# Two row blocks of the gated FFN's weights at a time: seven block products in place of eight

**Profile.** One profiled execution on the slowest core, in us unless ns is written; L12 is line 12 of the kernel. 1 busy time (PEld: TensorE's weight loads), 2 busy tenths in 40 slices (PEclk: granted clock), 3 DMA queues, 4 the chain that ended last, 5 costly groups with the idle time before them and its releaser, 6 DMA issues.

```text
span 1319.9 us, 18689 instructions; the slowest of 8 cores (1317.2 to 1319.9 us)
## 1 busy us (share of the span) xinstructions
PE 1266.7 (96%) x6824; PEld 616.7 (47%) x6824; DVE 838.8 (64%) x1205; ACT 450.4 (34%) x552; POOL 79.1 (6%) x150
## 2 busy tenths in 40 slices
PE   4999999999978999899999999999999999999995
PEld 1444566665655444344444444444444444444442
DVE  0221466777776556877777676676794388585863
ACT  0031487877888554133323223220010400000014
POOL 4000000000000000000100000000001000000000
PEclk9999999999999999999999999999999999999998
DMA  9999999999899999799998888885453855444426
GB/s 156 178 252 291 315 272 269 278 268 273 241 274 301 333 344 333 255 336 339 335 300 274 272 257 256 269 263 178 155 180 108 299 192 183 152 146 152 131 101 230
DMA packets 47761, 321.52 MB, mean 244 GB/s; under 512 B 5296, under 2 KB 5552, under 8 KB 11824
## 3 DMA queue, kind: packets, MB, share of 16 engines
q1 hardware_dynamic: 26640, 188.12, 44.4%
q0 software_dynamic: 21024, 132.13, 35.8%
HBM read 324.42 MB, written 16.78 MB: 259 GB/s over the span
## 4 chain that ended last, share of the span: by engine, by line
PE 82%; DMA 11%; DVE 3%; ACT 2%; issue 1%; POOL 1%; ACTq 0%; DVEq 0%; SPq 0%; POOLq 0%
PE ps L681 35%; PE ps L738 22%; PE ps L569 8%; DMA ST<-w_sb 7%; PE ps L597 5%; PE ps L619 5%; DMA X<-xT 4%; PE ps L554 3%; PE ps L544 3%; ACT PT L779 1%; ACT ST L763 1%; PE ps L666 1%; DVE QNE L946 0%; ACT XB L805 0%; DVE QNX L946 0%
## 5 line engine op out<-in xcount | busy, mean ns | idle before, releaser
L681 PE MATMUL ps<-XT,QNL 128*128 128x512 bf16 x1984 | 428.5, 379 | 0.0
L681 PEld LDWEIGHTS ps<-XT,QNL 128*128 128x128 bf16 x1984 | 194.1, 98 | 233.9
L738 PE MATMUL ps<-W2Q,G 128*128 128x512 bf16 x1376 | 297.5, 379 | 0.8 <-DVE G L1150 0.6
L738 PEld LDWEIGHTS ps<-W2Q,G 128*128 128x128 bf16 x1376 | 134.5, 98 | 163.6 <-issue 1.8
L779 ACT ACTIVATE PT<-ps 128x768 bf16<-128x768 f32 (+3 forms) x176 | 148.8, 867 | 79.9 <-PE ps L597 77.8
L946 DVE SCALAR_TENSOR_TENSOR QNL<-ST,SM,QNL 128x1024 bf16<-128x1024 f32 x124 | 159.3, 1285 | 13.6 <-DVE QNL L944 0.9
L569 PE MATMUL ps<-X,WQ 128*128 128x512 bf16 x512 | 130.2, 379 | 0.6 <-DVE SM L983 0.5
L763 ACT ACTIVATE ST<-ST 128x1024 f32<-128x1024 f32 (+1 forms) x79 | 108.1, 1369 | 60.8 <-DMA ST<-w_sb 60.8
L849 ACT ACTIVATE SIL<-ps,SM 128x512 f32<-128x512 f32 x52 | 35.8, 688 | 270.3 <-PE ps L681 270.3
L946 DVE SCALAR_TENSOR_TENSOR W2Q<-W2F,SM,W2Q 128x1024 bf16<-128x1024 f32 x88 | 110.9, 1260 | 9.5 <-DVE W2Q L944 0.5
L876 ACT ACTIVATE W2F<-W2F 128x2048 f32<-128x2048 f32 (+1 forms) x44 | 82.1, 1867 | 85.4 <-DMA W2F<-w_sb 85.4
(11 more groups left out here) (72 smaller groups left out, 850.5 us busy)
## 6 DMA issues: line engine op xcount, KB each, us to landing
ST<-w_sb SPq DMA_DIRECT2D x167, 1024.0 KB, 10.7
W2F<-w_sb POOLq DMA_DIRECT2D x80, 1024.0 KB, 9.3
X<-xT POOLq DMA_DIRECT2D x16, 512.0 KB, 49.9
WQ<-wq_sb POOLq DMA_DIRECT2D x16, 512.0 KB, 12.0
XR<-xq POOLq DMA_DIRECT2D x8, 1024.0 KB, 33.3
x1spill<-XR POOLq DMA_DIRECT2D x8, 1024.0 KB, 13.6
out<-X SPq DMA_DIRECT2D x7, 1024.0 KB, 4.0
W2F<-w_sb POOLq DMA_DIRECT2D x8, 768.0 KB, 7.5
```

The source lines that it names most:

```text
L681: mm = e.matmul(bank(b), qn(k)[:, ec * 128:(ec + 1) * 128], XT[:, ec * 1024 + hf * 512:ec * 1024 + (hf + 1) * 512], start=(ec == 0), stop= ...
L738: return e.matmul(bank(t), G[hc][:, t * 128:(t + 1) * 128], W2Q[j % 5][:, hl * 512:(hl + 1) * 512], start=(hc == 0), stop=(hc == NHC - 1))
```

**Timings so far.**

- median of 3 runs: 1320.82 us (1320.11 to 1496.72)
- profiled execution's own time: 1321.54 us
- its span (slowest core; all cores): 1319.9 us (1317.2 to 1319.9)
- PE busy: 1266.7 us (96%), 6824 matmuls
- DVE, ACT busy: 838.8 us (64%), 450.4 us (34%)
- DMA: 321.52 MB, mean 244 GB/s
- chain that ended last: PE 82%, DMA 11%, DVE 3%, ACT 2%

**Reference program.**

```python
x = layernorm(x + attention(x))            # x 4 x 2048 x 2048; 16 heads, 4 kv groups, causal
q(w) = clip(round(w / mean|w|), -1, 1) * mean|w|        # each weight becomes -s, 0 or s
h1 = x @ q(w1).T ; h3 = x @ q(w3).T        # w1, w3: 5461 x 2048
x = layernorm(x + (silu(h1) * h3) @ q(w2).T)            # w2: 2048 x 5461
```

**Patch.** The first 19 blocks of w1 and the first 3 of w3 stay as they were. The other 64 blocks are taken as 32 pairs ("quads"): 8 pairs of w3, then 12 of w1 and of w3 in turn. The two blocks, cut at half the features, form a 2x2 matrix of blocks (128 x 1024 each), and x, cut at half the features and half the tokens, another. Their product is made by seven block products of 8 matmuls each: three weight operands are used as they are, four are sums or differences (made by VectorE per quad); four of the x operands are differences (made by VectorE once; the last replaces a quarter of `XT`), three are quarters of `XT`. The results are put together in four PSUM banks and two SBUF tiles by five sums on VectorE and a copy on ScalarE. The tile is made ternary in another way: ScalarE scales it and rounds to int32, VectorE clips it to -1..1 (for some tiles ScalarE takes the sign instead, or VectorE does both steps). The 44 tiles of w2 go through up to five buffers in place of three. Four of the residual's slots, not two, are written behind the last tile for w3's mean.

```diff
+    ND = 3
+    QUAD = [("w3", i, i + 1) for i in range(ND, NF, 2)]
+    QUAD += [(wn, i, i + 1) for i in range(NF, NHC, 2) for wn in ("w1", "w3")]
...
-    SPL_LATE = (4, 5)
+    SPL_LATE = (7, 4, 5, 6)
...
+    ABS_N = {-1: 1, 0: 1, 1: 2, 2: 1, 3: 2, 4: 1, 5: 2, 6: 2, 7: 2, 23: 1, 24: 1, 26: 1}
+    for q in range(8, 23):
+        ABS_N[q] = 1 if q % 2 else 3 if q % 4 == 0 else 2
...
# TensorE
+        def product(q, m, i, a, x, first):
+            for k_ in range(8):
+                mm = e.matmul(bank(q_bank(q, i)), OPA[q % 2][a][:, k_ * 128:(k_ + 1) * 128], x(k_),
+                              start=(first and k_ == 0), stop=(k_ == 7), skip_group_check=True)
+            mm.then_inc(pm.up(), 1)
...
+            product(q, M1, 0, 0, quarter(0, 0), True)
+            w.wait_ge(sop, 4 * q + 2)
...
+            product(q, M6, 1, 5, summed(XS2), True)
+            wait_bank_of_pair(w, q, 2)
+            product(q, M5, 2, 4, summed(XS1), True)
...
+            product(q, M7, 3, 2, summed(XS3), True)
+            w.wait_ge(cp, q + 1)
+            product(q, M2, 0, 1, quarter(1, 0), False)
...
+            w.wait_ge(sop, 4 * q + 4)
+            w.wait_ge(po, po_no(q, V_))
+            product(q, M3, 2, 6, quarter(1, 1), False)
...
+            w.wait_ge(po, po_no(q, C22))
+            product(q, M4, 3, 3, quarter(0, 1), False)
# ScalarE
+        for q in range(NQ):
+            if q + 1 < NQ:
+                round_second(q + 1)
+            copy_m1(q)
+            if q and QUAD[q - 1][0] == "w1":
+                silu_in_place(q - 1, SIL[2], C21)
+            if QUAD[q][0] == "w3":
+                if q + 1 < NQ and t1_on_act(q + 1):
+                    first_tile(q + 1)
+                abs_w2(q, 0, 9)
...
# VectorE (clip: max with -1, min with 1; s_op: one sum of weight operands; result: one of the five sums)
+        for q in range(NQ):
+            w3 = QUAD[q][0] == "w3"
+            if q:
+                result(q - 1, C21)
+                if QUAD[q - 1][0] == "w3":
+                    gate_q(q - 1, G21)
+                s_op(q, 3)
+            if 0 < q < NQ - 1:
+                clip_second(q + 1)
+            if q == 0:
+                sum_x(XS3, 1, 1, 0, 1, 6)
+            result(q, P_)
...
+                s_op(q, 4)
+            result(q, V_)
...
+            if q + 1 < NQ:
+                s_op(q + 1, 1)
+            result(q, C22)
+            if w3:
+                gate_q(q, G22)
+            if q + 1 < NQ:
+                if not t1_on_act(q + 1):
+                    first_tile(q + 1)
+                s_op(q + 1, 2)
+            else:
+                quant_w2(0)
+            if w3:
+                gate_q(q, G11)
+            result(q, C12)
+            if w3:
+                gate_q(q, G12)
```

More of the change, by code:

```diff
@@ L193, in _build_nc @@
                + [("w3", i) for i in range(KEEP)])
-    WT = ([("w1", i) for i in range(NF)] + [("w3", i) for i in range(NF)]
-          + [(w, i) for i in range(NF, NHC) for w in ("w1", "w3")])
+    ND = 3
+    QUAD = [("w3", i, i + 1) for i in range(ND, NF, 2)]
+    QUAD += [(wn, i, i + 1) for i in range(NF, NHC, 2) for wn in ("w1", "w3")]
+    NQ = len(QUAD)
+    WT = [("w1", i) for i in range(NF)] + [("w3", i) for i in range(ND)]
     WK_OF = {t: k for k, t in enumerate(WT)}
-    NWT = len(WT)
+    WP = [(q, two) for q in range(1, NQ) for two in (True, False)]
     PRE = 8
@@ L204, in _build_nc @@
     NE = len(SPQ)
-    SPQ += [("w", k) for k in range(NF + KEEP, NWT)]
+    SPQ += [("p", m) for m in range(len(WP))]
     SLOT = [n % 5 if n < NE else (n - NE) % 3 for n in range(len(SPQ))]
@@ L211, in _build_nc, with load_of, t1_on_act, t1_no @@
         LOAD[("w", NF + i)] = LOAD[("a", NAB - KEEP + i)]
+    def load_of(q, two):
+        return LOAD[("p", WP.index((q, two)))] if q else LOAD[("w", NF + ND + two)]
+    def t1_on_act(q):
+        return q <= 8 or q % 2 == 0
+    def t1_no(q):
+        return len([1 for p in range(q + 1) if t1_on_act(p) == t1_on_act(q)])
+    def n3(q):
+        return len([1 for p in range(q) if QUAD[p][0] == "w3"])
+    def n1(q):
+        return len([1 for p in range(q) if QUAD[p][0] == "w1"])
     def act_steps(h):
@@ L322, in gate_no, with gates_of, pm_no, po_no @@
         return 2 * hc + hf
-    def wait_bank_of_unit(w, n, b, gen):
[L326 to L331, removed]
+    def gates_of(hc):
+        return 2 * hc + 2 if hc < ND else 2 * ND + 4 * ((hc - ND) // 2 + 1)
+    GT_ALL = 2 * NHC
+    M1, M6, M5, M7, M2, M3, M4 = range(1, 8)
+    P_, V_, C22, C12, C21 = range(1, 6)
+    G22, G11, G12, G21 = range(1, 5)
+    S22, S11, S12, S21 = range(1, 5)
+    def pm_no(q, m=7):
+        return 7 * q + m
+    def po_no(q, p):
+        return 5 * q + p
+    def gq_no(q, g):
+        return 2 * ND + 4 * n3(q) + g
+    def sq_no(q, i):
+        return 2 * NF + 4 * n1(q) + i
+    def q_bank(q, i):
+        return (2 + 4 * (q % 2) + i) % 8
+    def tmp0(q):
+        wn, h1, h2 = QUAD[q]
+        if wn == "w1":
+            return SIL[2]
+        return TG[h1 + 2] if q < 8 else TG[41] if q < NQ - 1 else TL[0]
+    def tmp1(q):
+        wn, h1, h2 = QUAD[q]
+        if wn == "w1":
+            return SIL[3]
+        return TG[h2 + 2] if q < 8 else TG[42] if q < NQ - 1 else TL[1]
+    def wait_bank_of_unit(w, n, b, gen):
         m = n - 1
@@ L353, in wait_bank_of_unit, with wait_bank_of_pair @@
             w.wait_ge(gt, gate_no(hc, hf) + 1)
+    def wait_bank_of_pair(w, q, i):
+        b = q_bank(q, i)
+        if q >= 2:
+            if i == 0:
+                if QUAD[q - 2][0] == "w1":
+                    w.wait_ge(si, sq_no(q - 2, S11))
+                else:
+                    w.wait_ge(gt, gq_no(q - 2, G11))
+            else:
+                w.wait_ge(po, po_no(q - 2, (None, P_, C12, C21)[i]))
+            if i == 1 and q == NQ - 2:
+                w.wait_ge(sf, 3)
+            return
+        n = FU_ALL - 1
+        while unit_bank(n) != b and n >= 2 * NF:
+            n -= 1
+        if n >= 2 * NF:
+            w.wait_ge(gt, gate_no(*UNIT_OF[n][1:]) + 1)
+        elif b == (2 * NF + 5) % 8:
+            w.wait_ge(sf, 2)
+        else:
+            while unit_bank(n) != b:
+                n -= 1
+            w.wait_ge(si, sil_no(*UNIT_OF[n][1:]) + 1)
     TRB = [(0, 1), (4, 7), (2, 3), (0, 1), (0, 1), (2, 3), (0, 1), (2, 3)]
     def sil_of(hc, hf):
-        return SILF[2 * hc + hf] if hc < NSF else SIL[(2 * hc + hf) % 4]
-    def qn_at(k):
-        return k % 7 if k < NF + KEEP else 7 + (k - NF - KEEP) % 4
+        if hc < NSF:
+            return SILF[2 * hc + hf]
+        return SIL[(2 * hc + hf) % 4 if hc < NF else (2 * (hc - NF) + hf) % 4]
     def qn(k):
-        return (QNE + QNX + QNL)[qn_at(k)]
+        return QNE[k % 4]
     def qn_no(k):
@@ L428, in sp_pass @@
                 was, j = SPQ[before[-1]]
-                if was == "a" and j >= NAB - KEEP:
+                if was == "p":
+                    q, two = WP[j]
+                    if two:
+                        w.wait_ge(t2, q + 1)
+                    else:
+                        w.wait_ge(sg if t1_on_act(q) else t1, t1_no(q))
+                elif was == "a" and j >= NAB - KEEP:
                     w.wait_ge(qn_s, qn_no(NF + j - (NAB - KEEP)))
@@ L703, in pe_pass, with quarter, summed @@
         scale_mm(1, b)
[L704 to L707, removed]
+        for hc in range(ND):
             for hf in range(2):
                 unit("w3", hc, hf)
[L710 to L717, removed]
+        def quarter(eh, th):
+            return lambda k_: xt3[:, eh * 8 + k_, th * 512:(th + 1) * 512]
+        def summed(t):
+            return lambda k_: t[:, k_ * 512:(k_ + 1) * 512]
+        def product(q, m, i, a, x, first):
+            assert pm.now() == pm_no(q, m) - 1
+            for k_ in range(8):
[3 more added lines that the diff above has]
+        for q in range(NQ):
+            wait_bank_of_pair(w, q, 0)
+            w.wait_ge(sg if t1_on_act(q) else t1, t1_no(q))
+            product(q, M1, 0, 0, quarter(0, 0), True)
+            wait_bank_of_pair(w, q, 1)
+            if q == NQ - 2 and not gen:
+                w.wait_ge(bd, 2)
+            w.wait_ge(sop, 4 * q + 2)
+            w.wait_ge(xsum, 2)
+            product(q, M6, 1, 5, summed(XS2), True)
+            wait_bank_of_pair(w, q, 2)
+            product(q, M5, 2, 4, summed(XS1), True)
+            wait_bank_of_pair(w, q, 3)
+            w.wait_ge(sop, 4 * q + 3)
+            w.wait_ge(xsum, 3)
+            product(q, M7, 3, 2, summed(XS3), True)
+            w.wait_ge(cp, q + 1)
+            product(q, M2, 0, 1, quarter(1, 0), False)
+            if q == NQ - 3:
+                b = q_bank(NQ - 4, 1)
+                w.wait_ge(po, po_no(NQ - 4, P_))
                 scale_mm(2, b)
@@ L729, in mm2 @@
                 else:
[L730 to L736, removed]
+                    wait_bank_of_w2(t)
+            w.wait_ge(gt, gates_of(hc))
             w.wait_ge(w2q_s, 2 * j + 2)
@@ L742, in pe_pass @@
```

(218 more changed lines are left out.)

179 lines of the change are left out of this document (109 added, 70 removed).

**Outcome.** The edit saved 3.4% of the run time.

| | before | after |
|---|---|---|
| median | 1320.84 us | 1275.22 us (1274.19 to 1275.57, 4 runs) |
| ratio | | 0.9655, 95% interval 0.9636 to 0.9674 |
| spans of the cores in the profile | 1317.2 to 1319.9 us | 1264.8 to 1274.0 us |
| PE matmuls | 6824 | 6568 |

The kernel became 45.6 us faster.

The account below looks back on a forecast made before the run. TensorE was taken to bound the FFN stage: 1320.8 - 54.8 (matmuls removed) + 15 (10 for stops, 5 for first quads and passage) - 2 (idle at w3's sum) = 1279 us. Predicted: 1280 us, range 1265 to 1304.

Parts of the forecast that it names:

- The main term: FFN quads on TensorE: each loses 8 of 64 matmuls, 256 x 0.214 = 54.8 us off the path.
- VectorE has room: In the quads: VectorE needs 10.6 us per w3 quad and 20.8 of 24 per w1/w3 pair, so it fits.
- The way to the slow side: VectorE sums and int32 clips at 1.25 ns per element: late pair 28.8 us, time near 1340; no chance of its own.
- Stops inside the quads: Late w2 tiles delay ScalarE's copy of the first product and hold TensorE: 10 us allowed.
- First quads and the passage to the w2 product: Four sums of x at the first quads, and the move to w2: 5 us allowed together.
- The 2 us given back at w3's sum: At w3's sum: 2 of 3.3 us of idle time saved, since two fewer spills run before it.
- The side terms of the forecast: Beside the matmuls removed: plus 15 us for stops, first quads and passage, minus 2 at w3's sum.

**Why the prediction was right, and which of its terms were not.**

The forecast was 1280 us; 1275.2 was measured, 45.6 us less than before. The cause is that 256 of TensorE's 6824 matmuls are gone from a stage in which it was busy all the time.

- **The main term, right.** Each of 32 quads makes seven block products of 8 matmuls where eight were made, 256 matmuls of 0.214 us or 54.8 us in all. With one product of each quad made a second time, and nothing else touched, the kernel took 1325.0 to 1325.2 us, 49.9 us more than the changed kernel, and 4 us more than the kernel before.
- **VectorE has room, right.** The forecast took 10.6 us of VectorE for an early quad and 20.8 for a late pair (20.9 by its own prices), of 12 and 24. It was busy for 80.5 of 100 us in the early quads (9.7 per quad) and 64.2 of 80 in the late ones (19.3 per pair). The bf16 weight sum of 1024 columns, estimated at 0.7 us from one of an eighth of its size, took 0.69, where a sum of half as many float32 columns out of PSUM takes 0.69 too. By the Trainium skill (VectorE: DVE Perf Modes, the perf-mode tier table) a bf16 tensor_tensor in SBUF runs at twice the float32 rate; the trace agrees.
- **The way to the slow side, refuted.** It had the sums and the int32 clips at 1.25 ns per element, and from that 28.8 us of VectorE for a late pair (29.2 by its own prices). The clip of 2048 elements took 1.22 us, 0.6 ns per element, a sum of 1024 took 0.69 us, 0.67 ns, and in the quads VectorE never became the limit.
- **Stops inside the quads, right in kind, too large.** Allowed were 10 us for late tiles that make ScalarE copy the first product late; the slowest core lost 3.0 us by TensorE's waits, at most 3.9 by missing matmuls, in two stops. ScalarE works down its list in order: it waited 4.4 and 2.6 us for w2 tiles of the mean, then rounded a weight tile, and reached the copy late. With half of the bytes of w2's reading for the mean left out, and ScalarE as busy, both stops went and the time fell to 1270.7 us (1270.5 to 1272.9). Weight tiles landed sooner in that run too (a median of 6.5 us in place of 12.1), so it shows late transfers as the cause, but not which of the two.
- **First quads and the passage to the w2 product, right in sum, wrong in its parts.** The 5 us allowed went wholly to the passage, 5.3 us: the first quads lost nothing (TensorE busy 100.00 of 100 us), although four sums of x run beside them. In the passage TensorE waited 4.1 us for VectorE to make w2 tiles ternary: 1.4 us at its start, and 2.7 us for a tile that took 21.5 us to land beside 8.4 MB of the residual. The rest goes with the clock (0.95 and 0.96 there).
- **The 2 us given back at w3's sum, wrong.** The forecast gave back 2 of TensorE's 3.3 us of idle time there, since two fewer slots of the residual are written ahead of it. Only 0.5 us of that idle time was a wait for the sum; 2.9 us, in both kernels, were VectorE making the first half tile ternary once the sum is known. And the two slots were not in the way: they were written some 140 us earlier, when DMA had room (from 400 to 420 us a share of 0.56 without them and 1.01 with them, on one core). With them put back ahead of the sum the kernel takes 1274.5 us, the same. So moving them did nothing that can be measured.

The side terms of the forecast came to 13 us (1279 us in all), and at most 9.2 were measured: 3.8 us, the difference between 1279 and 1275.2. That it came so near is in part luck: 6.1 us too much for the stops stands against 2 us that were not given back.

What stays open is whether the 5.3 us at the passage can be had. Reading the residual later removed the stop at 980 us, but put one at 1020 to 1040 us, where VectorE, late with w2 tiles that it had to wait for, came late to the sums of the first column block. Two spacings gave 0.9662 and 0.9665 of the time before, where the changed kernel has 0.9655; the sooner one with half of w2's reading for the mean gave 0.9637, against 0.962 for the half reading alone. From 980 to 1020 us the slowest cores of those runs move 319 to 340 GB/s at a DMA share of 0.93 to 1.00. By the Trainium skill (DMA: Bandwidth & Descriptors, Specifications) a core's share of HBM is about 358 GB/s. The 20 us windows above fit; over 2 us a core moved up to 422 (core 7 of the changed kernel, 532 to 534 us). An order that has w2 tiles ready before the quads end, as the kernel before had (53 GB/s from 980 to 1000 us, ahead of its own passage), was not tried: the buffers of the ternary w2 tiles now lie where the quads' operands lie.

**What to carry to other kernels.**

Where TensorE was busy without a gap and VectorE and ScalarE had at least a third of their time free, trading one block product in eight for sums on VectorE paid 45.6 of 54.8 us. Cost each sum from a row of its own type and place, and count the bytes per unit of time as well, since the stage now draws them faster (264 GB/s before, 308 after, from 740 us on). Look then at the ends: what was loaded ahead in memory that the new operands take is no longer ahead. Bytes taken out from in front of a stage help only if DMA had no room when they moved. An engine that works in order should not stand behind a load that may be late when it also serves the path.

**What the runs showed of the hardware that was not expected.**

A short wait of TensorE cost twice its length on some cores. At the passage core 1 waited 1.5 us and made 87 matmuls in 20 us at a granted clock of 1.00: 7 of 94 lost, 1.5 us. Core 0 waited 3.0 us there, and 66 were made at a mean clock of 0.83, part of the window at 1.2 GHz in place of 2.4: 28 lost, 6.0 us. The length of the wait alone does not decide it: a wait of 2.0 us on one core lowered the clock to 0.91 (the residual's order put back, core 0), one of 2.8 us on another did not (half of w2's reading for the mean, core 7, 1.00).

Eight cores that run the same program came to lie 9.2 us apart (1264.8 to 1274.0), where they had been 2.7 us apart. The window from 980 to 1000 us alone is 4.5 of the 7.1 us between cores 0 and 1 (21 matmuls); core 7, the slowest, lost more in the quads and at w3's sum as well.
